# Routing chain of a mixture-of-experts layer: order of the prefix-sum matmuls, seat matmuls in fp32r, and the tile experts computed earlier

### What is the reference?

```python
logits = jnp.dot(xf, w_gate)                          # 2048 x 8
top_logits, top_idx = jax.lax.top_k(logits, 2)
weights = jax.nn.softmax(top_logits, axis=-1)
sort_order = jnp.argsort(top_idx.reshape(-1))         # 4096 (token, expert) pairs
sorted_x = jnp.take(xf, sort_order // 2, axis=0)
group_sizes = jnp.bincount(top_idx.reshape(-1), length=8)
h0 = jax.lax.ragged_dot(sorted_x, wi_0, group_sizes)
h1 = jax.lax.ragged_dot(sorted_x, wi_1, group_sizes)
out_sorted = jax.lax.ragged_dot(silu(h0) * h1, wo, group_sizes)
# put back in token order; sum over a token's two experts, times weights
```

### What does the change do?

1. Of the 16 row transposes, the last five (11 to 15) are put behind the place and count matmuls in TensorE's order.
2. The 32 seat matmuls work in fp32r. The one-hot matrix and the filed values are written as fp32r. The weight is split into a rounded part and the rest, each with its own 39 columns, and one column of zeros is added (118 columns, before 78). VectorE makes the rounded part's columns and GpSimd the rest's; TensorE waits for both. A third VectorE operation adds the two halves after the seats.
3. The three operations that find each tile's expert stand on VectorE ahead of `reached` and `table`, and before stood behind the seat matrices. The first down-weight load waits for them and for the stored rows only, no longer for `ids` and `seats`.
4. Buffers are laid out anew: the two seat matrices lie on `reached` and `table`. The second seat matrix (c = 1) so waits until everything that reads `table` is done.

```diff
--- before.py
+++ after.py
@@ -1403,15 +1403,17 @@
     place = t.at("rt_place", [P, NT, E], F32, R + 3)
     picked = t.at("rt_picked", [P, 2, NT, E], F32, R + 8)
     spread = t.at("rt_spread", [P, TILES, E], F32, R + 9)
-    small = t.at("rt_small", [P, 11, NP], F32, R + 10.5)
+    small = t.at("rt_small", [P, 13, NP], F32, R + 10.5)
     m1, m2, ex = (small[:, i, 0:NT] for i in range(3))
     count, tiles, ends, begins = (small[:, i, 0:E] for i in range(3, 7))
-    where, begun, inside, weight = (small[:, i, :] for i in range(7, 11))
+    where, begun, inside, weight, weight_hi, weight_lo = (small[:, i, :] for i in range(7, 13))
     which = t.at("rt_which", [P, TILES], F32, R + 1)
-    seat = [t.at(f"rt_seat{i}", [P, CH, P], F32, W + 4 * i) for i in range(2)]
-    reached = t.at("rt_reached", [P, NP, TILES + 1], F32, W + 8)
-    table = t.at("rt_table", [P, NP, TILES], F32, W + 13.25)
-    filed = t.at("rt_filed", [P, NP, 2, TILES], F32, W + 18.25)
+    FILED = 3 * TILES + 1
+    files = t.at("rt_filed", [P, NP, FILED], FR, W)
+    filed = files[:, :, 0:3 * TILES].rearrange("p n (a j) -> p n a j", a=3)
+    reached = t.at("rt_reached", [P, NP, TILES + 1], F32, W + 15.25)
+    table = t.at("rt_table", [P, NP, TILES], F32, W + 20.5)
+    seat = [t.at(f"rt_seat{i}", [P, CH, P], FR, W + 15.25 + 5.25 * i) for i in range(2)]
     spare, second, dump = (t.at(f"rt_{n}", [P, TILES], F32, R + 1.5 + 0.25 * i) for i, n in enumerate(("spare", "second", "dump")))
     ids, seats, wts, expert = t.ids, t.seats, t.wts, t.expert
 
@@ -1431,9 +1433,9 @@
     new = [t.at(f"moe_new{i}", [P, D], F32, W + 2 * i) for i in range(2)]
 
     (s_logit, s_lrow, s_lg, s_turn, s_row, s_both, s_place, s_d, s_e, s_chain, s_exp, s_inside, s_seat,
-     s_met, s_table, s_filed, s_ids, s_wts) = (
+     s_met, s_table, s_filed, s_ids, s_wts, s_parts) = (
         sem(f"moe_{n}") for n in ("logit", "lrow", "lg", "turn", "row", "both", "place", "d", "e", "chain",
-                                  "expert", "inside", "seat", "met", "table", "filed", "ids", "wts"))
+                                  "expert", "inside", "seat", "met", "table", "filed", "ids", "wts", "parts"))
     s_kept = [sem(f"moe_kept{i}") for i in range(3)]
     s_in, s_st = t.s_in, t.s_st
     s_wo = [sem(f"moe_wo{i}") for i in range(3)]
@@ -1443,7 +1445,7 @@
                                   "out"))
     s_back, s_sum, s_new, s_add, s_stats = (sem(f"moe_{n}") for n in ("back", "sum", "new", "add", "stats"))
     XT, UP, OUT, HT = psum[0:2], psum[2:4], psum[4:6], psum[6:8]
-    TURN, PLACE, COUNT, SEATS = psum[4:8], psum[2][:, 0:NT * E], psum[3][:, 0:E], psum[1][:, 0:2 * TILES]
+    TURN, PLACE, COUNT, SEATS = psum[4:8], psum[2][:, 0:NT * E], psum[3][:, 0:E], psum[1][:, 0:FILED]
     SUM = psum[0:4]
 
     with nc.Block() as block:
@@ -1462,8 +1464,9 @@
             sp.wait_ge(s_exp, 1)
             for i in range(3):
                 sp.wait_ge(s_kept[i], 16 * ((NT - i + 2) // 3))
+            load_down(0)
             sp.wait_ge(s_ids, 2)
-            for j in range(TILES):
+            for j in range(1, TILES):
                 load_down(j)
             sp.wait_ge(s_up, TILES)
             for g in range(NT // 4):
@@ -1499,7 +1502,7 @@
             for q in range(4):
                 mm = nc.tensor.transpose(psum[1][:, q * P:(q + 1) * P], logit_rows[:, q * P:(q + 1) * P], t.ident)
             mm.then_inc(s_lg, 1)
-            for n in range(4, NT):
+            for n in range(4, 11):
                 back(n)
 
             pe.wait_ge(s_both, 1)
@@ -1509,12 +1512,14 @@
                                  both[:, 0:NT - s, :].rearrange("p n e -> p (n e)"), start=False, stop=(s == NT - 1))
             pe.wait_ge(s_both, 2)
             nc.tensor.matmul(COUNT, t.avg[:, :], count, start=True, stop=True).then_inc(s_place, 1)
-
-            pe.wait_ge(s_filed, 3)
+            for n in range(11, NT):
+                back(n)
+
+            pe.wait_ge(s_filed, 4)
             for i in range(NP):
                 pe.wait_ge(s_seat, i // CH + 1)
                 mm = nc.tensor.matmul(SEATS, seat[i // CH % 2][:, i % CH, :],
-                                      filed[:, i, :, :].rearrange("p a j -> p (a j)"), start=(i == 0),
+                                      files[:, i, :], start=(i == 0),
                                       stop=(i == NP - 1))
                 if i % CH == CH - 1:
                     mm.then_inc(s_met, 1)
@@ -1686,6 +1691,10 @@
                 ins = tt(picked[:, s, :, :], picks[:, s, :, :], place[:, :, :], ALU.mult)
             link(ins)
             link(v.tensor_reduce(where, picked[:, :, :, :].rearrange("p s n e -> p (s n) e"), AX.X, ALU.add))
+            link(tt(spread[:, :, :], steps[:, 0:TILES].unsqueeze(2).broadcast_to([P, TILES, E]),
+                    ends.unsqueeze(1).broadcast_to([P, TILES, E]), ALU.is_ge))
+            link(v.tensor_reduce(which[:, :], spread[:, :, :], AX.X, ALU.add))
+            v.tensor_scalar(expert[:, :], which[:, :], float(E - 1), None, ALU.min).then_inc(s_exp, 1)
             dve.wait_ge(s_turn, NT)
             link(tt(reached[:, :, :], where.unsqueeze(2).broadcast_to([P, NP, TILES + 1]),
                     steps[:, 0:TILES + 1].unsqueeze(1).broadcast_to([P, NP, TILES + 1]), ALU.is_ge))
@@ -1697,18 +1706,18 @@
             link(v.tensor_scalar(m1, ex, 1.0, None, ALU.add))
             link(v.reciprocal(weight[:, 0:NT], m1))
             link(tt(weight[:, NT:NP], ex, weight[:, 0:NT], ALU.mult))
+            link(v.tensor_copy(weight_hi.bitcast(FR), weight))
+            tt(weight_lo, weight, weight_hi, ALU.subtract).then_inc(s_parts, 1)
             dve.wait_ge(s_table, 1)
-            tt(filed[:, :, 1, :], table[:, :, :], weight.unsqueeze(2).broadcast_to([P, NP, TILES]),
+            tt(filed[:, :, 1, :], table[:, :, :], weight_hi.unsqueeze(2).broadcast_to([P, NP, TILES]),
                ALU.mult).then_inc(s_filed, 1)
             for c in range(NP // CH):
+                if c == 1:
+                    dve.wait_ge(s_filed, 4)
                 if c >= 2:
                     dve.wait_ge(s_met, c - 1)
                 tt(seat[c % 2][:, :, :], steps.unsqueeze(1).broadcast_to([P, CH, P]),
                    inside[:, c * CH:(c + 1) * CH].unsqueeze(2).broadcast_to([P, CH, P]), ALU.is_equal).then_inc(s_seat, 1)
-            link(tt(spread[:, :, :], steps[:, 0:TILES].unsqueeze(2).broadcast_to([P, TILES, E]),
-                    ends.unsqueeze(1).broadcast_to([P, TILES, E]), ALU.is_ge))
-            link(v.tensor_reduce(which[:, :], spread[:, :, :], AX.X, ALU.add))
-            v.tensor_scalar(expert[:, :], which[:, :], float(E - 1), None, ALU.min).then_inc(s_exp, 1)
             dve.wait_ge(s_met, NP // CH)
             pair = SEATS[:, 0:TILES]
             v.tensor_scalar(spare[:, :], pair, 0.5, None, ALU.is_lt)
@@ -1716,7 +1725,8 @@
             link(tt(dump[:, :], pair, spare[:, :], ALU.add))
             v.scalar_tensor_tensor(out=ids[:, :], in0=dump[:, :], scalar=-1.0, in1=second[:, :], op0=ALU.add,
                                    op1=ALU.subtract).then_inc(s_ids, 1)
-            v.tensor_copy(wts[:, :], SEATS[:, TILES:2 * TILES]).then_inc(s_wts, 1)
+            link(v.tensor_copy(wts[:, :], SEATS[:, TILES:2 * TILES]))
+            tt(wts[:, :], wts[:, :], SEATS[:, 2 * TILES:3 * TILES], ALU.add).then_inc(s_wts, 1)
             link(tt(spare[:, :], spare[:, :], beyond, ALU.mult))
             v.scalar_tensor_tensor(out=seats[:, :], in0=dump[:, :], scalar=-1.0, in1=spare[:, :], op0=ALU.add,
                                    op1=ALU.add).then_inc(s_ids, 1)
@@ -1782,6 +1792,10 @@
                 part = slice(s * NT, (s + 1) * NT)
                 nc.gpsimd.tensor_tensor(filed[:, part, 0, :], table[:, part, :],
                                         tokens[:, part].unsqueeze(2).broadcast_to([P, NT, TILES]), ALU.mult).then_inc(s_filed, 1)
+            nc.gpsimd.memset(files[:, :, 3 * TILES:FILED].bitcast(F32), 0.0)
+            pool.wait_ge(s_parts, 1)
+            nc.gpsimd.tensor_tensor(filed[:, :, 2, :], table[:, :, :], weight_lo.unsqueeze(2).broadcast_to([P, NP, TILES]),
+                                    ALU.mult).then_inc(s_filed, 1)
             for i in range(3):
                 pool.wait_ge(s_kept[i], 16 * ((NT - i + 2) // 3))
             pool.wait_ge(s_ids, 2)
```

### What does the profiler show before the change?

One profiled execution on the slowest core, in us unless ns is written; L12 is line 12 of the kernel. 1 busy time (PEld: TensorE's weight loads), 2 busy tenths in 40 slices (PEclk: granted clock), 3 DMA queues, 4 the chain that ended last, 5 costly groups with the idle time before them and its releaser, 6 DMA issues. The chain is left out here.

```text
span 2099.7 us, 26136 instructions
## 1 busy us (share of the span) xinstructions
PE 1881.8 (90%) x8776; PEld 1321.9 (63%) x8776; DVE 1147.8 (55%) x2604; ACT 793.7 (38%) x1519; POOL 484.8 (23%) x624
## 2 busy tenths in 40 slices
PE   6996999999865999669978999998989999999996
PEld 4564555554745777437865555554758888888885
DVE  5566666666675454364336666665764444444443
ACT  2243666666062555232004666665052112121110
POOL 0002234432502333100002344333501111111110
PEclk8987999999986999889997999999989999999998
DMA  7103344343462666771013343433330000000002
GB/s 283 61 1 83 85 95 113 84 114 82 181 245 70 211 214 213 287 285 45 1 25 71 87 112 85 113 83 105 158 141 1 30 31 31 31 0 30 31 1 81
DMA packets 72621, 209.75 MB, mean 100 GB/s; under 512 B 19120, under 2 KB 19760, under 8 KB 67632
## 3 DMA queue, kind: packets, MB, share of 16 engines
q1 hardware_dynamic: 66256, 187.71, 29.2%
q0 software_dynamic: 6240, 20.45, 2.9%
HBM read 113.48 MB, written 35.65 MB: 71 GB/s over the span
## 5 line engine op out<-in xcount | busy, mean ns | idle before, releaser
L1040 ACT ACTIVATE at_pt<-bank 128x512 f32<-128x512 f32 (+3 forms) x768 | 323.0, 496 | 208.3 <-PE bank L969 208.1
L1076 DVE CUSTOM_DVE_ANT_0 bank<-bank,neg_row 128x128 f32<-128x128 f32 (+3 forms) x512 | 241.3, 513 | 218.5 <-PE bank L934 218.5
L969 PE MATMUL bank<-at_qs,at_ks 128*128 128x512 f32 (+3 forms) x768 | 266.0, 386 | 28.8 <-ACT at_pt L1040 26.3
L959 PE MATMUL bank<-at_pt,at_ve 128*64 128x512 f32 (+3 forms) x1536 | 290.9, 500 | 0.0
L934 PE MATMUL bank<-at_ks,at_qs 96*128 96x512 f32 (+3 forms) x768 | 241.1, 372 | 36.2 <-DMA at_ks<-at_kh 33.0
L969 PEld LDWEIGHTS bank<-at_qs,at_ks 128*128 128x128 f32 x768 | 138.7, 190 | 172.4 <-issue 74.8
L869 POOL TENSOR_SCALAR_AFFINE_SELECT at_pt<-at_pt 128x256 f32<-128x256 f32 x256 | 110.1, 431 | 457.0 <-ACT at_pt L1040 455.2
L1907 PE MATMUL bank<-h_l1b_hi,ffn_whi 128*128 128x512 f32 x512 | 200.5, 392 | 8.1 <-DVE h_l1b_lo L2037 8.1
L1907 PE MATMUL bank<-h_l1b_lo,ffn_whi 128*128 128x512 f32 x512 | 200.3, 391 | 0.0
L1907 PE MATMUL bank<-h_l1b_hi,ffn_wlo 128*128 128x512 f32 x512 | 200.1, 391 | 0.0
L2049 POOL TENSOR_TENSOR ffn_hidlo<-ffn_hid,ffn_hidhi 128x512 fp32r<-128x512 f32 x64 | 82.6, 1290 | 475.7 <-ACT ffn_hidhi L1956 475.7
(11 more groups left out here) (317 smaller groups left out, 3303.7 us busy)
## 6 DMA issues: line engine op xcount, KB each, us to landing
moe_wo<-in_L_ffn_wo SPq DMA_DIRECT2D x39, 512.0 KB, 4.1
at_qs<-at_qh SPq DMA_DIRECT2D x128, 128.0 KB, 2.3
at_ks<-at_kh SPq DMA_DIRECT2D x128, 128.0 KB, 2.4
wmod<-in_L_wmod SPq DMA_DIRECT2D x12, 1024.0 KB, 11.2
at_ks<-at_kl SPq DMA_DIRECT2D x64, 128.0 KB, 2.4
at_qs<-at_ql SPq DMA_DIRECT2D x64, 128.0 KB, 2.4
k_l<-inverse SPq DMA_DIRECT2D x64, 128.0 KB, 2.7
moe_wi<-in_L_ffn_wi SPq DMA_DIRECT2D x8, 1024.0 KB, 8.0
```

The lines of the kernel that those rows point to most:

```text
L959: mm = nc.tensor.matmul(POD[64 * a:64 * a + 64, at:QC], ve[p][:, tb, a, :], pt[s % PTS][:, a, at:QC], start=(tb == 0), stop=(tb == 4 * c + 3))
L969: nc.tensor.matmul(PS2[u % 3][:, at:QC], ks[p][:, a, tb * P:(tb + 1) * P], qs[p][:, a, c * QC + at:(c + 1) * QC], start=True, stop=True).t ...
L1040: nc.scalar.activation(pt[s % PTS][:, a, at:QC], PS2[u % 3][:, at:QC], ACT.Exp).then_inc(s_exp, 1)
L1076: nc.vector.tensor_tensor_reduce(out=here, in0=here, in1=t.neg_row[:, QC - n:QC], scale=-1.0, scalar=3e38, op0=ALU.add, op1=ALU.min, accum ...
```

### How fast was the old version?

| what | value |
|---|---|
| time, median of 3 runs (lowest, highest) | 2103.91 us (2103.58, 2105.08) |
| profiled execution, its own time | 2101.41 us |
| span of that execution | 2099.7 us |
| TensorE busy over the span | 1881.8 us (90%) |
| VectorE, ScalarE, GpSimd busy | 1147.8, 793.7, 484.8 us |
| 616 to 628 us: granted clock of TensorE | 1.00 |
| 640 to 655 us: TensorE busy, granted clock | 13.87 us, 0.50 |
| 663 to 665 us: TensorE busy, DMA share, GB/s | 0.00 us, 1.00, 373 |
| 670 to 850 us (expert tiles): TensorE busy, granted clock | 177.14 us, 1.00 |
| moe_row gathers up to 700 us, issue to landing | 3.2 lowest, 3.5 median, 9.0 us longest |

### What did the forecast say?

One serial chain (place matmuls, VectorE's tables, seat matmuls, ids, first gather) was taken to bind the kernel. Terms -3.8 + 1.2 + 2.8 + 0.2 - 7 - 2, about -9 us, gave 2095.0 us, range 2090.0 to 2100.0.

### Faster or slower?

About level: a run takes 0.42% less time than it did.

The changed kernel took 2095.81 us (median of 6 runs, 2092.67 to 2096.9), the kernel before 2103.74 us (median of 6, 2100.91 to 2105.08). The ratio is 0.9958, with a 95% interval of 0.9947 to 0.9969. That is 7.9 us between the medians, and 8.8 us by the ratio. The time lies in the stated range of 2090 to 2100, 0.8 us from the forecast.

What follows compares the result with a forecast made beforehand.

Steps and rivals of the forecast that it cites:

- Place matmuls ahead of the last five row transposes: On TensorE, place matmuls placed behind transpose 10 should end at about 624.1 us instead of starting their long run at 624.20: -3.8 us.
- Tile-expert operations: On VectorE, the three operations finding each tile's expert, about 1.2 us in all, move onto the serial chain: +1.2 us.
- Splitting the weight and a third filing on GpSimd: Before the seat matmuls, the split adds about 0.4 us on VectorE and GpSimd files one more third: net cost about 2.8 us.
- VectorE's own filing: GpSimd's extra filing was expected to exclude VectorE's 1.46 us filing and seat matrix rather than overlap them.
- Seat matmuls halved: On TensorE, 64 instructions taking 13.91 us become 32 fp32r instructions taking about 7.0 us: -7 us.
- The strongest counter-argument: Seat matmuls not halved, VectorE's seat matrices and GpSimd's filing set the pace, gather still 11.41 us: time stays at 2103 us.
- Gather 2 us shorter: First transposes of gathered rows waited 11.41 us; with one of three down-weight loads moved ahead, 2 us less.
- Everything behind moves forward by the same amount: Expert tiles behind the chain keep TensorE busy 177.14 of 180 us, so a shorter chain should move everything after it forward.

### Why was the prediction right, and which terms were off?

The main cause of the measured 0.42% is that one serial chain, from the ranking of the logits to the first gathered token rows, became 10.1 us shorter (45.63 to 35.52 us in the two traces, 35.76 in a second trace of the changed kernel), and that TensorE works nearly without a break behind it (busy 177.14 of 180 us before, 171.61 of 175 us after). Putting the parts back one at a time accounts for it. Counted from the ranking's last operation, the first gather went out 7.02 us sooner (at 29.36 instead of 36.38 us). With the old order of the place matmuls put back it went out 3.88 us later, with fp32 seats and filing put back 4.22 us later, and the three tile-expert operations moved onto the chain cost 1.13 us (627.46 to 628.59; read from the rows, no run has them at their old place). Together that is 6.97 us. From its issue to the first rows on TensorE the gather took 9.25 us before and 6.16 us after, 6.40 us in the second trace, and with the early down-weight load put back 8.54 us. Here the traces scatter: in the six that have the early load it took 5.95 to 6.56 us, so the load's share is known to half a microsecond at best.

Read at the first gathered rows, the three parts are 4.28, 4.60 and 2.37 us. Less 1.13 us they give 10.12 us, against 10.11 us between the two traces, but that this agrees to a hundredth is luck: against the second trace of the changed kernel the same parts give 9.40 us for 9.87 us. How far the whole time follows is the last point of the list.

- Place matmuls ahead of the last five row transposes, forecast at -3.8 us: VectorE's wait was 3.93 us long and is gone; the counts come 3.94 us sooner. With the order alone put back, the wait was 3.90 us and the kernel took 2097.35 us (ratio 0.9972, 0.9952 to 0.9992). The five transposes ended at 626.79, ahead of the first operation that needs them (628.59), so they cost the chain nothing.
- Tile-expert operations, +1.2 us: measured 1.13 us.
- Splitting the weight and a third filing on GpSimd, +2.8 us: right in mechanism, a little too dear: it cost 2.40 us. With seats and filing in fp32 in one part the first seat matmul started that much sooner; with the fp32r seats kept and the second weight part alone left out, 2.19 us sooner. The exclusion is in the rows: a seat matrix on VectorE took 3.306 us instead of 1.22 while GpSimd filed, and 1.226 us at most when GpSimd's filing was left out. VectorE's own filing, forecast to suffer too, kept its length (1.45 us); there GpSimd's filing took longer (3.43 us, against 2.43 us for as many values in two parts). The Trainium skill, page "SBUF — State Buffer", section "Who interferes with whom", says that a VectorE instruction with two SBUF inputs contends with a GpSimd instruction that reads SBUF; by that rule the trace agrees.
- Seat matmuls halved, -7 us: 13.91 us became 7.05 us. With 78 instead of 118 columns they took 7.02 us, so it is the number of instructions that counts. The strongest counter-argument had feared VectorE's seat matrices and GpSimd's filing as the new limit. They were that for the first seat matmul only; the third and fourth matrices waited for TensorE (0.98 and 0.48 us) and not the other way round.
- Gather 2 us shorter: mis-sized. The first transposes of gathered rows waited 8.56 us instead of 11.41, 2.85 us less, although the sum of the two halves adds 0.24 us within that wait; from issue to rows the gather won 3.09 us. With the load put back behind ids and seats, the rows came 2.37 us later, so its place explains that much. The remaining 0.7 us isn't explained; one trace of each kernel can't tell it from scatter.
- Everything behind moves forward by the same amount: the step that the sum took for granted, and it held only roughly. The forecast's terms add up to -8.6 us (rounded there to -9) and the chain gave -10.1, but the medians differ by 7.9 us, and by the ratio it is 8.8 us. In one trace 1.4 us went because TensorE's clock rose 7.9 us after the first transposes, before's 5.3 us. In a second trace of the same kernel it rose after 5.4 us and only 0.1 us went. Between the first and the last expert tile's output the eight traces took 186.8 to 188.9 us, and from there to the end 1228.5 to 1233.2 us, although the program is the same in these stretches. Each spread is as large as the 2.2 us that are missing. So two small misses offset each other, and that the forecast came within 0.8 us is in part luck: the chain gained more than forecast, and of what happens behind it the runs don't show whether a part is lost or only hidden by scatter.

That last point bounds what the whole times can say. With the early load put back the kernel took 2094.47 us, no more than the changed kernel's 2095.42 and 2095.81 us, although the first gathered rows came 2.37 us later in its trace; its ratio to before, 0.9965 (0.9948 to 0.9981), doesn't tell it from the changed kernel's 0.9958 and 0.9961. So the load's gain is shown on the chain and not in the whole time. Without the second weight part the kernel took 2089.78 us, 6 us less than changed for a chain 2.26 us shorter. With fp32 seats it took 2099.66 us, ratio 0.9986 (0.9972 to 1.0), clear of the changed kernel's 0.9958 (0.9947 to 0.9969): of the parts put back, only the fp32r seats show in the whole time beyond its noise.

### What carries over to other kernels?

Where one serial chain holds back a stage that then runs without a break, put the chain's matmuls ahead of work that has slack in the same in-order engine, and read the gain as the wait that they end. For small matmuls in such a chain, each with its own weights as here, count instructions before columns: going from two instructions per matmul to one halved the time, and 40 more columns (118 instead of 78) were free at the half clock; wider ones weren't tried. Before moving a helper operation to GpSimd, ask what VectorE does in the meantime. Where its operations read two SBUF tensors, as here, price the two as if they ran one after the other.

### What did the runs show of the hardware that I had not expected?

- TensorE was busy for 13.87 of 15 us in the fp32 seat matmuls at a granted clock of 0.50 throughout, the level of 1.2 GHz, and never rose to 2.4 GHz; with 512-column fp32r matmuls it rose from 0.50 within 5.3 to 7.9 us in the first tiles, and within 6.7 us in 20 such matmuls added behind the seat matmuls. The half clock is dear in the chain: the 30 instructions of the place matmuls (fp32, 120 columns) took 3.41 us at a granted clock of 1.00, 0.114 us each, and the changed seat matmuls (fp32r, 118 columns) 7.05 us for 32 at 0.50, 0.220 us each. At the price of the place matmuls they would take some 3.6 us (an estimate; no run has them at the full clock). The Trainium skill, page "TensorE: Matmul & The Clock Gate", section "What's actually happening", sets the clock by how busy TensorE has been recently. The expert tiles agree with it; the seat matmuls, busy by the profile and yet at the half clock, don't, and there the measurement decides.
- The clock can fall again just when the work begins: after these 20 added matmuls it was at 1.00 up to 661 us and at 0.50 from 663 us, behind an idle stretch of 1.83 us and two short bursts of transposes.
- The moment of the rise differs by 2.5 us between two executions of the same program (5.4 and 7.9 us after the first transposes), which moves the tiles behind by about 1 us.
- VectorE and GpSimd seem to have taken turns by whole instructions rather than to have slowed each other evenly: VectorE's filing kept its 1.45 us while GpSimd's beside it took 3.43 us, and the seat matrix that ran into GpSimd's filing took 3.306 us instead of 1.22 and ended some 1.1 us after that filing.
